# A graph network kernel on one core: GpSimd takes a sixth of the node one-hots, compare tables move to PSUM, and two early loads are issued differently

**Profiler page.** The page is one execution under the profiler, slowest core; times in us unless marked ns, Lnnn a source line. Parts: engine busy times, 40 slices in busy tenths (PEclk is TensorE's granted clock), DMA queues, the critical chain, the costliest instruction groups (busy, mean ns, idle before and its releaser), DMA issues.

```text
span 427.9 us, 8944 instructions
## 1 busy us (share of the span) xinstructions
PE 351.0 (82%) x3643; PEld 292.1 (68%) x3643; DVE 259.7 (61%) x581; ACT 176.4 (41%) x519; POOL 30.2 (7%) x55
## 2 busy tenths in 40 slices
PE   1555798878877887599978776999999999999992
PEld 0323454554444554299978766899999889999982
DVE  5651999979998999732766688323344450323333
ACT  4121699469874888521111111233233312333332
POOL 2000000000000000040112210100000110000000
PEclk9986899989999899979989998999999999999997
DMA  4213300000000000010011100100000000000001
GB/s 114 48 37 108 93 1 2 2 2 2 1 2 2 2 2 2 0 51 2 2 49 51 51 5 3 3 2 2 2 0 2 2 3 2 13 13 12 3 14 32
DMA packets 18140, 7.83 MB, mean 18 GB/s; under 512 B 11840, under 2 KB 17572, under 8 KB 18094
## 3 DMA queue, kind: packets, MB, share of 16 engines
q1 hardware_dynamic: 17422, 5.06, 4.9%
q0 software_dynamic: 672, 2.14, 1.8%
HBM read 5.92 MB, written 2.46 MB: 20 GB/s over the span
## 4 chain that ended last, share of the span: by engine, by line
PE 43%; DVE 40%; DMA 5%; SPq 3%; ACT 3%; issue 3%; POOL 2%; DVEq 0%; ACTq 0%
PE ps L926 26%; DVE phase L310 13%; DVE phase L312 8%; PE ps L911 4%; DMA phase<-phase 4%; PE ps L912 3%; PE ps L809 2%; PE ps L897 2%; POOL stage L565 2%; SPq L1019 2%; PE ps L791 1%; DVE stage L481 1%; PE ps L796 1%; DVE phase L430 1%; PE ps L899 1%
## 5 line engine op out<-in xcount | busy, mean ns | idle before, releaser
L926 PE MATMUL ps<-phase,counts 125*128 125x192 bf16 (+1 forms) x1875 | 176.1, 251 | 4.8 <-DVE phase L391 3.3
L926 PEld LDWEIGHTS ps<-phase,counts 125*128 125x128 bf16 x1875 | 165.6, 101 | 8.7 <-DVE phase L391 3.4
L809 PEld LDWEIGHTS ps<-phase 128*128 128x128 bf16 x1044 | 53.7, 112 | 61.4 <-DVE phase L312 53.5
L641 ACT ACTIVATE counts<-ps 128x900 bf16<-128x900 f32 x87 | 79.9, 919 | 35.2 <-PE ps L809 30.5
L809 PE MATMUL ps<-phase 128*128 128x75 bf16 x1044 | 66.0, 227 | 26.3 <-DVE phase L312 26.3
L310 DVE TENSOR_TENSOR phase<-stage,phase 128x1500 bf16<-128x1500 bf16 x87 | 81.1, 932 | 3.0 <-PE ps L809 2.7
L702 ACT COPY phase<-ps 128x125 f32<-128x125 f32 x75 | 19.9, 265 | 128.6 <-PE ps L897 66.5
L430 DVE TENSOR_REDUCE phase<-ps 125x256 f32<-125x768 f32 (+2 forms) x21 | 18.3, 871 | 69.6 <-PE ps L926 62.8
L312 DVE TENSOR_TENSOR phase<-phase 128x900 bf16<-128x900 bf16 x87 | 53.8, 619 | 0.0
L818 PE MATMUL ps<-counts,identb 128*128 128x450 bf16 x174 | 52.8, 387 | 0.2 <-ACT counts L641 0.2
L467 DVE TENSOR_TENSOR phase<-phase 125x256 f32<-125x256 f32 (+2 forms) x14 | 5.6, 397 | 43.0 <-ACT phase L723 43.0
(11 more groups left out here) (125 smaller groups left out, 313.8 us busy)
## 6 DMA issues: line engine op xcount, KB each, us to landing
xs<-in_x SPq DMA_DIRECT2D x1, 781.2 KB
out<-xs SPq DMA_DIRECT2D x5, 125.0 KB
phase<-phase SPq DMA_DIRECT2D x2, 222.2 KB
edge_pairs<-in_dst SPq DMA_DIRECT2D x1, 402.5 KB
edge_pairs<-in_edge_weight SPq DMA_DIRECT2D x1, 402.5 KB
edge_pairs<-in_dst SPq DMA_DIRECT2D x1, 402.0 KB
edge_pairs<-in_edge_weight SPq DMA_DIRECT2D x1, 402.0 KB
counts<-in_dst SPq DMA_DIRECT2D x1, 384.0 KB
```

The costliest lines, as they stand in the source:

```text
L641: act(counts[:, :, GD * g:GD * (g + 1)].rearrange("p b (k n) -> p b k n", k=2), ps_win[g % 2][:, :, 0:HALF * KEYS].rearrange("p k (b n) -> ...
L809: last = mm(o, hot_s[:, q, w // J, :, w % J], hot_k[:, q, w // J, :, w % J].rearrange("p (b d) -> p b d", b=NB), start=True, stop=True, sk ...
L926: last = mm(ps_sum[(t * NG + g) % 2][:, n, 0:width], counts[0:P, s, k * P:k * P + 128], parts[t % 2][0:P, s, 0:width], start=(s == 0 and n ...
```

**Timings so far.**

| what | value |
|---|---|
| median of 3 runs | 429.35 us (429.0 to 429.38) |
| the profiled execution, its own time | 429.82 us |
| span of its profile | 427.9 us |
| TensorE busy, of the span | 351.0 us (82%) |
| VectorE busy | 259.7 us (61%) |
| ScalarE busy | 176.4 us (41%) |
| GpSimd busy | 30.2 us (7%) |
| mean granted TensorE clock | 0.954 of full speed |

**Task.**

```python
h = relu(layernorm(x))
deg = segment_sum(ones, src, N); dis = where(deg > 0, rsqrt(deg), 0)
w = -(dis[src] * dis[dst])
tx1 = segment_sum(w[:, None] * h[src], dst, N)
x = x + relu(h @ W[0] + tx1 @ W[1] + b)
hv = relu(layernorm(x))
for t in range(2):
    feat = concat([hv[dst], hv[src], edge_weight], axis=1)
    a = segment_sum(feat @ W_msg[t].T + b_msg[t], dst, N)
    hv = gru_cell(a, hv, W_ih[t], W_hh[t], b_ih[t], b_hh[t])
return x + hv
```

**Modification.** The list of `hot_s` is split: VectorE makes the first five of six pairs of windows of each group, GpSimd the last two windows (w = 10, 11), one compare each, and TensorE waits for GpSimd's count before w = 10. The two tables that VectorE compares with are copied once to a bank of PSUM, and the other uses of PSUM banks 5 to 7 are moved together to make room. The DMA that shifts a table by one row is cut into rows 0 to 111 and 112 to 126. The feature load `xs` is issued from ScalarE's queue instead of SyncE's. Two waits on `rows_out` become waits on `lanes_out`.

```diff
+OWN = 5
-        ps_deg, ps_lane, ps_misc, ps_wt = ps[:, 4, :], ps[:, 5:8:2, :], ps[:, 6, :], ps[:, 7, :]
-        ps_idx, ps_total = ps[:, 6, 400:400 + NHB], ps[0:1, 6, 440:441]
+        ps_deg, ps_lane, ps_misc, ps_wt = ps[:, 4, :], ps[:, 5:7, :], ps[:, 5, :], ps[:, 6, :]
+        ps_idx, ps_total = ps[:, 5, 400:400 + NHB], ps[0:1, 5, 440:441]
+        ps_tab = ps[:, 7, 0:(ROW + KEYS) * J // 2]
+        ps_iota_s = ps_tab.bitcast(BF16)[:, 0:ROW * J].rearrange("p (k j) -> p k j", j=J)
+        ps_iota_k = ps_tab.bitcast(BF16)[:, ROW * J:].rearrange("p (k j) -> p k j", j=J)
...
-                tt(hot_s[:, q, :, 0:P, :], iota_s[:, 0:P, :].unsqueeze(1).broadcast_to([128, GW // J, P, J]),
-                   of(key_s, P), ALU.is_equal)
-                tt(hot_k[:, q], iota_k.unsqueeze(1).broadcast_to([128, GW // J, KEYS, J]),
+                tt(hot_s[:, q, 0:OWN, 0:P, :], ps_iota_s[:, 0:P, :].unsqueeze(1).broadcast_to([128, OWN, P, J]),
+                   of(key_s, P)[:, 0:OWN], ALU.is_equal)
+                tt(hot_k[:, q], ps_iota_k.unsqueeze(1).broadcast_to([128, GW // J, KEYS, J]),
                    of(key_k, KEYS), ALU.is_equal).then_inc(hots_ready, 1)
...
+            link(nc.vector.tensor_copy(ps_tab[:, 0:ROW * J // 2], iota_s.rearrange("p k j -> p (k j)").bitcast(F32)))
+            link(nc.vector.tensor_copy(ps_tab[:, ROW * J // 2:], iota_k.rearrange("p k j -> p (k j)").bitcast(F32)))
...
+            def pool_one_hots(n):
+
+                if n in FIRST:
+                    g.wait_ge(keys_made, FIRST.index(n) + 1)
+                if n >= 2:
+                    g.wait_ge(group_summed, n - 1)
+                for w in range(J * OWN, GW):
+                    gp.tensor_scalar(hot_s[:, n % 2, w // J, 0:P, w % J], iota_s[:, 0:P, 0],
+                                     key_s[:, GW * n + w:GW * n + w + 1], None, ALU.is_equal).then_inc(pool_hots, 1)
+
+            g.wait_ge(hot_tables, 3)
+            g.wait_ge(tails_set, 6)
+            for n in range(NGRP):
+                pool_one_hots(n)
...
             a.wait_ge(dst_in, 48)
+            a.dma_start(xs[:, :, :], x.rearrange("(b p) f -> p b f", p=P)).then_inc(x_in, 16)
             act(tab_d, dst_t, ACT.Copy, bias=-float(MID)).then_inc(dst_table, 1)
...
                 if j > 0:
-                    pe.wait_ge(rows_out, j)
+                    pe.wait_ge(lanes_out, j)
...
-                        pe.wait_ge(tables_shifted, 64)
+                        pe.wait_ge(tables_shifted, 96)
...
                 for w in range(GW):
+                    if w == J * OWN:
+                        pe.wait_ge(pool_hots, (GW - J * OWN) * (g + 1))
...
-                    pe.wait_ge(rows_out, STEPS)
+                    pe.wait_ge(lanes_out, STEPS)
...
-            sp.dma_start(xs[:, :, :], x.rearrange("(b p) f -> p b f", p=P)).then_inc(x_in, 16)
...
-                sp.dma_start(to[0:127, :], table[1:128, :]).then_inc(tables_shifted, 16)
+                sp.dma_start(to[0:112, :], table[1:113, :]).then_inc(tables_shifted, 16)
+                sp.dma_start(to[112:127, :], table[113:128, :]).then_inc(tables_shifted, 16)
                 sp.dma_start(to[127:128, 0:whole], table[0:1, ROW:]).then_inc(tables_shifted, 16)
```

More of the change, by code:

```diff
@@ L171, in build_program @@
         keys_made = sem("keys_made")
+        pool_hots = sem("pool_hots")
         hots_ready, group_summed, group_out = sem("hots_ready"), sem("group_summed"), sem("group_out")
```

**Estimate beforehand.** VectorE was taken to wait for shifted tables at the start and to set the pace of the groups from 45 us. 429.4 - 9 (start) - 8.5 (groups) + 1 = 412.9, a little more gain gives 412 us, range 404.5 to 419.5.

**Effect.** Run time went down by 4.2%.

The changed kernel takes 411.19 us (median of 4 runs, 410.71 to 411.73) beside 429.29 us for the kernel before: a ratio of 0.958, 95% interval 0.9563 to 0.9597, 18.1 us less. The profiled execution took 411.2 us, its span is 409.3 us (427.9 before).

A forecast was written before the change was run, and what follows sets the result against it.

The forecast's parts named there:

- The start, 9 us forecast: Before the keys of step 1: shifted tables cut at 112 rows arrive before TensorE could use them, about 28 us; 9 us off.
- One transfer engine: From 20 to 37 us the 222 KB shifted tables seem to go through one DMA engine; cut, they can use all sixteen.
- The late issue behind the feature load: At the start, the issue of L1019 was held 6.5 us behind the feature load, which now leaves from ScalarE's queue.
- The compare of 1250 columns: VectorE's first compare in each group falls from 1500 to 1250 columns and loses 0.13 us of 0.85 us.
- the 1 to 3 us set aside for a slower start: VectorE's compares with PSUM operands keep two columns a cycle; a slightly slower start of them would eat 1 to 3 us.
- GpSimd's two compares in 0.6 us: In each group, GpSimd's two compares of 125 columns take about 0.6 us together, inside 1.26 us.
- The groups, 8.5 us forecast less 1: From 45 us on, the shorter first compare saves 8.5 us over about 65 groups; the sum adds 1 us back.
- The way to slower: PSUM tables cost VectorE's compares their double rate: about 65 us more over some 75 groups, 485 us; slower got 6%.

**Why the prediction held, and which terms were off.**

Forecast: 412 us, 404.5 to 419.5, faster. Measured: 411.19 us. The main cause is the cut of the shifting DMA from one piece of 127 rows into 112 and 15: alone in the kernel before it gave 417.85 us, 11.9 us less than the kernel before took beside it, while the whole change gave 18.1 us. GpSimd's sixth of the compares gave about 5 us more (416.25 us with everything but the share). It does so only with VectorE's tables in PSUM: with the share kept and the tables in SBUF the kernel took 467.97 us.

- **The start, 9 us forecast, 10.2 in the trace: right.** The step was that TensorE waits at 37.1 us for tables that travel through one engine, and that cut tables would be there before 28 us. The 112-row pieces land in 3.0 us, where the chain before had 17.1 us of transfer, and TensorE's wait of 9.1 us is gone: its next products start at 28.3 us instead of 37.1. The other 1.4 us were not in the sum. In the kernel before TensorE had stood idle, its granted clock was 0.50 of full speed from 32 to 38 us, and the products after the wait ran 3.8 us; in the changed kernel they ran 2.4 us. The first two sets of these products, before and then after:

```profile
37.11 2.05 PE L791 MATMUL ps<-phase 128*128 128x324 f16 x7 [9.07 <-DMA phase<-phase]
38.95 1.68 PE L796 MATMUL ps<-phase 128*128 128x324 f16 x7
```

```profile
28.32 1.13 PE L815 MATMUL ps<-phase 128*128 128x324 f16 x7
29.29 1.13 PE L820 MATMUL ps<-phase 128*128 128x324 f16 x7
```

- **One transfer engine: right, though a row was read too widely.** The prediction saw the DMA engines at one tenth or less and some 25 GB/s from 20 to 37 us. That holds to about 29 us; from there to 37 us the slices have up to five tenths and 130 GB/s, as weight loads run beside the shift. Before them, from 20 to 23 us, the mean busy share of the 16 engines is 0.07, about one of the sixteen. By the Trainium skill (DMA: Bandwidth & Descriptors, "Why a DMA increments its semaphore by 16 and not by 1") a DMA uses the largest number of engines, up to 16, that divides its outermost dimension, so one engine for 127 rows and 16 for 112; the traces agree, with some 25 GB/s in the slices from 20 to 29 us before and 3.0 us to landing after.
- **The late issue behind the feature load: a wrong side reason.** The prediction named the 6.5 us that the queue was held as a second cause. Moving the load alone gave 1.1 us (428.6 us), as the same queue then stood 6.2 us behind the uncut shift, and moving it back in the changed kernel left 411.83 us.
- **The compare of 1250 columns, 0.13 us less a group: right.** 0.85 us became 0.72 us. The tables in PSUM cost VectorE nothing: with all 1500 columns out of PSUM the compare takes 0.85 us, and the 1 to 3 us set aside for a slower start did not come. With everything but GpSimd's share the parts after the keys of step 1 took 134.8 us, beside 135.8 us in the kernel before.
- **GpSimd's two compares in 0.6 us: this step failed by size.** They take 1.25 us, 0.626 us each. The estimate took two rows of GpSimd's copies, 0.40 and 0.63 us, as copies of 256 columns and scaled them down by columns. Both rows are means over several shapes, and the second holds one copy of 2.12 us; the other copies of 125x256 f32 took 0.40 us and one of 125x128 f32 0.30 us. So a compare of 125 columns takes twice as long as a copy of about its own width. It did no harm, as VectorE's new pace is 1.25 us as well, so GpSimd only just keeps up, and TensorE never waited for it.
- **A cost that was not in the sum.** The row marks and picks of VectorE (seven compares with a scalar each) now meet a busy GpSimd: in step 3 the seven marks go from 1.51 to 1.95 us on the chain and the seven picks from 1.60 to 1.85, and in step 2 the same. With everything but GpSimd's share they kept their old length. That is 1.4 us over these two steps, and 0.4 us more in step 1, where they lie in the start.
- **The groups, 8.5 us forecast less 1: 8.5 us in the trace.** From the keys of step 1 to the degrees 135.8 us became 127.3. The size is right, but partly by terms that offset each other. In these parts the first compare's time on the chain fell from 57.6 us (67 compares) to 47.3 (65), more than the 8.5 us forecast, and the second compare's by 1.3 us. Against that stand the 1.4 us of marks and picks just named and 1.5 us of products with the layers' weights that came onto the chain. Against the kernel with everything but the share, the trace shows 7.6 us; the timed difference is 5 us, because that kernel's start was 2.1 us shorter: TensorE ran two sets of products at 23 us at full pace there (1.1 us for seven) and at half in the changed kernel (2.0 us). Why they ran at full pace in that one kernel is open; one profile of each was read.
- **What else the change holds is small.** The kernel with everything but the share and the kernel with the cut alone, timed beside the same 429.71 us, differ by 1.6 us (416.25 and 417.85), and in their traces that much stands in the start (29.3 and 30.9 us to the keys of step 1). The tables in PSUM, the moved load and the two changed waits together are worth no more; the changed waits were not run alone.
- **The way to slower, tables in PSUM at half rate and 485 us, did not happen.** The opposite placing is the costly one. With the tables in SBUF and GpSimd's share kept, the kernel took 467.97 us: VectorE's compares kept their length, GpSimd's went from 0.63 to 1.07 us each, and TensorE waited for them. By the Trainium skill (SBUF - State Buffer, "Who interferes with whom") a VectorE instruction with two SBUF inputs contends with a GpSimd instruction that reads SBUF and one with a single SBUF input doesn't, while `tensor_scalar` can do so in its two-port modes; the trace agrees with all three: 1.07 us, 0.63 us, and the longer marks and picks.

**What to carry to other kernels.**

Count the partitions of an SBUF to SBUF copy before anything else: 127 rows in one DMA cost 12 us here, and one more issue per table, with 112 rows in the first, took them back. Work can be handed from VectorE to GpSimd if the compares that VectorE makes beside it read no more than one operand from SBUF (with two, the kernel here took 468 us instead of 411), and some short instructions with a scalar may still grow, as the marks and picks did. Hand over only as much as GpSimd finishes within VectorE's new pace, measured for that instruction and not scaled from another; here two small compares in twelve were all there was room for. An issue that is held up in a queue is no cause until what stands behind it has been shown to be late because of it.

**What the runs showed that was not expected.**

- GpSimd's compare of 128 x 125 bf16 with a scalar takes 0.626 us, its copy of 125 x 128 f32 0.30 us.
- When GpSimd and VectorE contend over compares with two SBUF inputs, only GpSimd's grow (0.63 to 1.07 us); VectorE's first compare stays at 0.81 us, and VectorE loses time through TensorE. The marks and picks with a scalar do grow on VectorE beside GpSimd's compares, single ones from 0.30 to 0.41 us.
- TensorE's half pace at 23 to 27 us stands beside a granted clock of 1.00 in the stretches 20 to 26 and 26 to 32 us: that column does not show every slow stretch, and the length of a product has to be read beside it. In the kernel before, from 32 to 38 us, it does show it (0.50), and so it does with the load back on SyncE's queue, where the same products took 1.4 and 2.1 us beside 0.75 from 23 to 26 us.
- The uncut shift also holds the queue that issues it: with the load moved away, the issue behind the first whole shift took 6.22 us and the one behind the second 9.96 us. With the cut alone these issues took 0.93 and 0.82 us.
